# Convolution from the transposed features that the similarity step made, and the up bias as a loaded row

**Profile.** One profiled execution on the slowest core, in us unless ns is written; L12 is line 12 of the kernel. 1 busy time (PEld: TensorE's weight loads), 2 busy tenths in 40 slices (PEclk: granted clock), 3 DMA queues, 4 the chain that ended last, 5 costly groups with the idle time before them and its releaser, 6 DMA issues.

```text
span 1116.6 us, 19980 instructions
## 1 busy us (share of the span) xinstructions
PE 955.3 (86%) x6861; PEld 617.1 (55%) x6861; DVE 646.5 (58%) x1335; ACT 461.9 (41%) x689; POOL 365.1 (33%) x335
## 2 busy tenths in 40 slices
PE   3696599899999999999278885599689999999995
PEld 2453255555665566565145553367356777777774
DVE  6666367559568766965757765487753333333332
ACT  1211565533464333333246774477433333333331
POOL 5700122223333333332047774100222333333322
PEclk9855699999999999999679997699989999999998
DMA  8500222156456776661226654932121222222221
GB/s 273 168 0 1 58 58 58 58 163 192 134 171 187 203 207 204 195 180 38 95 59 205 215 183 134 196 116 75 38 80 25 39 39 39 39 39 41 42 35 19
DMA packets 65628, 120.09 MB, mean 108 GB/s; under 512 B 10195, under 2 KB 35976, under 8 KB 65539
## 3 DMA queue, kind: packets, MB, share of 16 engines
q1 hardware_dynamic: 51139, 95.25, 28.4%
q0 software_dynamic: 14400, 23.60, 10.1%
HBM read 101.91 MB, written 16.91 MB: 106 GB/s over the span
## 4 chain that ended last, share of the span: by engine, by line
PE 39%; issue 28%; POOL 15%; DVE 10%; DMA 4%; ACT 3%; DVEq 0%; POOLq 0%; SPq 0%; ACTq 0%
POOL h L648 11%; PE ps L1695 9%; PE ps L1696 8%; PE ps L1697 8%; PE ps L1690 4%; POOL hT L655 2%; PE ps L2139 2%; PE ps L1758 2%; POOL answers_by_choice L669 1%; PE ps L1999 1%; DVE R L1473 1%; PE ps L1759 1%; PE ps L2092 1%; PE ps L2094 1%; PE ps L2093 1%
## 5 line engine op out<-in xcount | busy, mean ns | idle before, releaser
L648 POOL TENSOR_TENSOR h<-h,R 128x512 f32<-128x512 f32 x96 | 127.5, 1329 | 346.5 <-ACT h L797 273.2
L1695 PE MATMUL ps<-R 128*128 128x512 f16 (+1 forms) x448 | 154.5, 358 | 20.0 <-DVE R L1227 13.2
L1696 PE MATMUL ps<-R 128*128 128x512 f16 (+1 forms) x448 | 154.3, 357 | 0.0
L1697 PE MATMUL ps<-R 128*128 128x512 f16 (+1 forms) x448 | 154.1, 357 | 0.0
L1256 DVE TENSOR_TENSOR h<-ps,h 128x512 f32<-128x512 f32 x96 | 66.3, 690 | 120.7 <-POOL h L648 120.3
L803 ACT ACTIVATE hT<-h 128x512 f16<-128x512 f32 x96 | 60.5, 630 | 175.9 <-DVE h L1256 170.0
L983 ACT ACTIVATE h<-ps,unscale 128x1024 f32<-128x1024 f32 x39 | 43.5, 1116 | 181.4 <-PE ps L1697 181.4
L700 POOL DMA_INDIRECT out_tokens<-ybuf,token x39 | 61.8, 1585 | 165.0 <-DVE ybuf L1670 165.0
L1695 PE MATMUL ps<-R,hT 128*128 x390 | 106.6, 273 | 2.8 <-DVE h L1536 1.2
L1883 PE MATMUL ps<-R,hT 128*128 128x256 f16 x384 | 104.7, 273 | 2.5 <-DVE hT L1260 2.5
L1696 PE MATMUL ps<-R,hT 128*128 x390 | 106.6, 273 | 0.0
(11 more groups left out here) (334 smaller groups left out, 2018.2 us busy)
## 6 DMA issues: line engine op xcount, KB each, us to landing
R<-weights_by_expert SPq DMA_DIRECT2D x192, 128.0 KB, 3.7
R<-in_w SPq DMA_DIRECT2D x46, 512.0 KB, 4.0
spare<-in_w SPq DMA_DIRECT2D x42, 512.0 KB, 4.1
R<-in_wgu SPq DMA_DIRECT2D x32, 192.0 KB, 5.9
R<-in_wd SPq DMA_DIRECT2D x8, 384.0 KB, 6.1
X<-answers_by_choice POOLq DMA_DIRECT2D x6, 512.0 KB, 10.5
X<-in_x SPq DMA_DIRECT2D x4, 512.0 KB, 5.6
R<-in_w2c SPq DMA_DIRECT2D x4, 512.0 KB, 4.3
```

Of the source, the lines that this page charges most:

```text
L648: pool.tensor_tensor(s_gate[:, b], s_gate[:, b], combs[:, n % RING], ALU.mult).then_inc(m_comb, 1)
L1695: nc.tensor.matmul(out, a_hi, w_hi, start=start, stop=False)
L1696: nc.tensor.matmul(out, a_hi, w_lo, start=False, stop=False)
L1697: return nc.tensor.matmul(out, a_lo, w_hi, start=False, stop=stop)
```

**Timings so far.**

- measured, median of 3: 1118.99 us (1118.79 to 1119.82)
- the profiled execution: 1118.32 us, its span 1116.6 us
- busy: PE, DVE, ACT, POOL: 955.3 (86%), 646.5 (58%), 461.9 (41%), 365.1 us (33%)
- VectorE on a tile of the convolution: feature 0.58, residual 0.42, statistics 0.43 us
- VectorE's look at an eighth of the weights: 2.54 us
- ScalarE's GELU of a sparse tile, from PSUM: 1.12 us

**Task.**

```python
# x: (8, 256, 16, 16), 2048 tokens of 256 channels: 16 tiles of 128 tokens
feature = ln_c(x)                                   # over channels
fn = feature / max(norm(feature), 1e-12)
vol = 25 similarities of fn with its shifted self   # a 5x5 window
x = x + relu(concat([feature, vol]) @ conv_w.T + conv_b)
t = t + experts0(ln_t(t))      # 16 experts, 8 chosen, all computed: the dense stage
x = x + experts1(ln_c(x))      # 8 experts, 2 chosen: 39 tiles of slots
# last: 8 experts, 2 chosen (39 tiles of slots), and a shared one
h = gelu(einsum("btd,efd->btef", x, W1) + b1)       # 256 -> 1024: the up bias is b1
y = einsum("btef,edf->bted", h, W2) + b2            # 1024 -> 256
out = SCALE * (shared(x) + sum(y * gates))
```

**Patch.** In the similarity step ScalarE copies each image's transposed unit features out of PSUM in f32 as well (fnT32) and they are kept. The convolution takes them from there: TensorE makes the product of the unit features in one half of a bank and that of the similarities and the bias in the other; ScalarE multiplies the first by the length of each token's feature, and VectorE adds the second, rectifies and adds to X. Four banks are used in turn. The feature of a tile on VectorE, its transposes and their copy are gone. Five of the eight looks at the weights come ahead of the tiles, and the norm, rows, transposes and logits of the first lot, and the scales and first splits, stand among tiles 5 to 15. The loops of the first two steps are unrolled. In the sparse stage the bias products are gone; SyncE loads the expert's row of the bias to all partitions (512 KB a tile, two buffers in the place of X), VectorE makes unscale x PSUM + bias into SBUF, and ScalarE takes the GELU in place.

```diff
-        conv_w = spare[:, 0:KC * C].rearrange("p (k n) -> p k n", k=KC)
-        vol_w = spare[0:OFFSETS + 1, KC * C:(KC + 1) * C]
+        conv_weights = R[:, n_scratch + TOKENS // 8 * 9:n_scratch + TOKENS // 2 * 3]
+        conv_w = conv_weights[:, 0:KC * C].rearrange("p (k n) -> p k n", k=KC)
+        vol_w = conv_weights[0:OFFSETS + 1, KC * C:(KC + 1) * C]
...
-        volT = carve(o, TOKENS); o += TOKENS
+        volT = carve(n_scratch + TOKENS // 2 * 3, TOKENS); o += TOKENS
+        fnT32 = carve(n_scratch + TOKENS // 2 * 5, KC * TOKENS).rearrange("p (b k n) -> p b k n", b=IMAGES, k=KC)
         fn2 = carve(o, 4 * C).rearrange("p (b i c) -> p b i c", b=2, i=2); o += 4 * C
-        volcur = carve(o, 2 * P)[0:32].rearrange("p (b n) -> p b n", b=2)
+
+        conv_own = fn2.rearrange("p b i c -> p (b i) c")
...
+            def bias_load(t):
+
+                if t >= 2:
+                    sp.wait_ge(g_act, SLOT_TILES + t - 1)
+                e = sp.value_load(tmap[0:1, t:t + 1], min_val=0, max_val=E1 - 1)
+                sp.dma_start(bias_rows[:, t % 2], b1_d[bass.ds(e, 1)].broadcast_to((P, FD))).then_inc(bias_in[t % 2], 16)
+
+            sp.wait_ge(r_done[1], 1)
+            for t in range(2):
+                bias_load(t)
             out_store(LOTS - 1)
+            for t in range(2, SLOT_TILES):
+                bias_load(t)
...
-            def image(b, p, first=False):
+            nc.scalar.activation(lt[1][:], lt[3][:], ACT.Sqrt, scale=float(C)).then_inc(std_ok, 1)
+
+            def image(b, p):
                 act.wait_ge(fnT_ok, b + 1)
-                if not first:
+                nc.scalar.activation(fnT32[:, b], ps[:, 4 + 2 * p, :].rearrange("p (k n) -> p k n", k=KC), ACT.Copy)
+                if b >= 2:
                     act.wait_ge(gram_ok, b - 1)
                 nc.scalar.activation(padT[:, p, 0, :, PAD * COLS:(PAD + ROWS) * COLS],
                                      ps[:, 4 + 2 * p, :].rearrange("p (k n) -> p k n", k=KC), ACT.Copy, scale=FEATURE_SCALE).then_inc(pad_high, 1)
 
-            for b in range(2):
-                image(b, b, True)
-            with act.Fori(1, IMAGES // 2) as m:
-                for p in range(2):
-                    image(m * 2 + p, p)
-            act.wait_ge(vol_ok, 1)
+            for b in range(IMAGES):
+                image(b, b % 2)
...
+                act.wait_ge(vol_ok, half + 1)
...
-            def feature_T(t, b, first=False):
-                if not first:
-                    act.wait_ge(conv_ok, t - 1)
-                nc.scalar.activation(volcur[0:OFFSETS, b], volT[0:OFFSETS, bass.ts(t, P)], ACT.Copy)
-                act.wait_ge(fT_ok, t + 1)
-                nc.scalar.activation(hT[:, b, 0:KC, :], ps[:, 4 + 2 * b, 0:KC * P].rearrange("p (k n) -> p k n", k=KC), ACT.Copy).then_inc(fT_out, 1)
-
-            for t in range(2):
-                feature_T(t, t, True)
-            with act.Fori(1, TILES // 2) as m:
-                for b in range(2):
-                    feature_T(m * 2 + b, b)
-
-
-            std()
+            def own_part(t):
+
+                act.wait_ge(conv_ok, t + 1)
+                if t >= 4:
+                    act.wait_ge(x1_ok, t - 3)
+                nc.scalar.activation(conv_own[:, t % 4], ps[:, t % 4, 0:C], ACT.Copy, scale=length[:, t:t + 1]).then_inc(own_ok, 1)
+
+            def root(i, lo, hi, turn):
+
+                nc.scalar.activation(lt[3][:, 0:1], scaled_eps[:, 0:1], ACT.Sqrt)
+                act.wait_ge(moments_ok, turn)
+                nc.scalar.activation(lt[0][:, lo:hi], moments[:, lo:hi, 1], ACT.Sqrt, scale=1 / TOKEN_SCALE ** 2, bias=scaled_eps[:, i:i + 1]).then_inc(root_ok, 1)
...
-            act.wait_ge(conv_ok, TILES)
+            for t in range(LOT + 1):
+                own_part(t)
+            root(1, 0, LOT, 1)
+            own_part(5)
             for t in range(2):
                 rows_hi(0, t)
+            own_part(6)
+            own_part(7)
             for t in range(LOT):
                 rows_home(0, t, xnT[:, 0, :, :, t * P:(t + 1) * P], (6, 4)[t % 2])
                 if t + 2 < LOT:
                     rows_hi(0, t + 2)
+                own_part(8 + t)
+            for t in range(12, TILES):
+                own_part(t)
             act.wait_ge(scales0_ok, 1)
             for j in range(SPLIT_AHEAD):
                 weights_hi(j)
             softmax0(0)
+            root(1, LOT, TILES, 2)
             comb_rows(0)
...
             def gelu_wide(t):
-                act.wait_ge(g_up, SLOT_TILES + t + 1)
-                if t >= 2:
-                    act.wait_ge(g_hT, SLOT_TILES + t - 1)
-                elif t == 0:
-                    act.wait_ge(s_gate_ok, SHARED_STEPS)
+                act.wait_ge(g_act, SLOT_TILES + t + 1)
                 b = t % 2
-                nc.scalar.activation(h[:, b, :], ps[:, 2 * b:2 * b + 2, :].rearrange("p j n -> p (j n)"), ACT.Gelu_apprx_tanh,
-                                     scale=unscale[:, 0:1]).then_inc(g_h, 1)
+                nc.scalar.activation(h[:, b, :], h[:, b, :], ACT.Gelu_apprx_tanh).then_inc(g_h, 1)
...
+            def look0(m):
+
+                dve.wait_ge(w0_in[m >= PAIRS - 3], 80 * (3 if m >= PAIRS - 3 else PAIRS - 3))
+                nc.vector.tensor_reduce(peaks0[:, m * 9:(m + 1) * 9], regQ[:, m * W0:(m + 1) * W0].rearrange("p (b n) -> p b n", n=C), AX.X, ALU.max,
+                                        apply_absolute_value=True).then_inc(dv, 1)
+                step[0] += 1
+
+            def peaks0_in():
+
+                dve.wait_ge(dv, step[0])
+                by_block = peaks0.rearrange("p (j b) -> p j b", b=9)
+                nc.vector.tensor_reduce(peak0[:, 0:1], by_block[:, :, 0:6], AX.XY, ALU.max)
+                nc.vector.tensor_reduce(peak0[:, 1:2], by_block[:, :, 6:9], AX.XY, ALU.max).then_inc(peak_ok, 1)
+
+            def residual(t):
+
+                both = conv_own[:, t % 4]
+                dve.wait_ge(own_ok, t + 1)
+                link(nc.vector.tensor_tensor(both, both, ps[:, t % 4, C:2 * C], ALU.add))
+                nc.vector.scalar_tensor_tensor(out=X[:, t, :], in0=both, scalar=0.0, in1=X[:, t, :], op0=ALU.max, op1=ALU.add).then_inc(x1_ok, 1)
+                dve.wait_ge(x1_ok, t + 1)
+                tile_stats(t).then_inc(stats, 1)
...
-            def tile_feature(t, b, first=False):
-                if not first:
-                    dve.wait_ge(fT_ok, t - 1)
-                x = X[:, t, :] if isinstance(t, int) else at(X, t)
-                nc.vector.tensor_scalar(xcur[:, b], x, mean[:, bass.ds(t, 1)], rstd[:, bass.ds(t, 1)], ALU.subtract, ALU.mult).then_inc(f_ok, 1)
-
-            def residual(t, b):
-                x = X[:, t, :] if isinstance(t, int) else at(X, t)
-                dve.wait_ge(conv_ok, t + 1)
-                nc.vector.scalar_tensor_tensor(out=x, in0=ps[:, b, 0:C], scalar=0.0, in1=x, op0=ALU.max, op1=ALU.add).then_inc(x1_ok, 1)
-                dve.wait_ge(x1_ok, t + 1)
-                nc.vector.bn_stats(st[:, t, :] if isinstance(t, int) else at(st, t), x).then_inc(stats, 1)
-
-            for t in range(2):
-                tile_feature(t, t, True)
-
-
             dve.wait_ge(small_in, 16 * 11)
             nc.vector.tensor_reduce(peak_b[:], bias_f[:, 0:FD], AX.X, ALU.max, apply_absolute_value=True).then_inc(bias_peak, 1)
-            dve.wait_ge(w0_in, 80 * PAIRS)
-
-            with dve.Fori(0, TILES // 2 - 1) as m:
-                for b in range(2):
-                    tile_feature(m * 2 + (2 + b), b)
-                    residual(m * 2 + b, b)
-
-                nc.vector.tensor_reduce(peaks0[:, bass.ds(m * 9, 9)],
-                                        regQ[:, bass.ds(m * W0, W0)].rearrange("p (b n) -> p b n", n=C), AX.X, ALU.max,
-                                        apply_absolute_value=True).then_inc(dv, 1)
-            step[0] += TILES // 2 - 1
-            for t in range(TILES - 2, TILES):
-                residual(t, t % 2)
-            nc.vector.tensor_reduce(peaks0[:, 9 * (PAIRS - 1):9 * PAIRS], regQ[:, n_0 - W0:n_0].rearrange("p (b n) -> p b n", n=C),
-                                    AX.X, ALU.max, apply_absolute_value=True).then_inc(dv, 1)
-            step[0] += 1
-            dve.wait_ge(dv, step[0])
-            by_block = peaks0.rearrange("p (j b) -> p j b", b=9)
-            nc.vector.tensor_reduce(peak0[:, 0:1], by_block[:, :, 0:6], AX.XY, ALU.max)
-            nc.vector.tensor_reduce(peak0[:, 1:2], by_block[:, :, 6:9], AX.XY, ALU.max).then_inc(peak_ok, 1)
+            for m in range(PAIRS - 3):
+                look0(m)
...
-            norm(1, LN_EPS)
-            link(nc.vector.tensor_scalar(rstd_s[:], rstd[:], TOKEN_SCALE, None, ALU.mult))
-            widen(1, 5, 2, peak0_T)
-            nc.vector.scalar_tensor_tensor(out=shift_s[:], in0=mean[:], scalar=-1.0, in1=rstd_s[:], op0=ALU.mult, op1=ALU.mult).then_inc(normed_ok[0], 1)
+            for t in range(LOT + 1):
+                residual(t)
```

(178 more changed lines are left out.)

47 lines of the change are left out of this document (3 added, 44 removed).

**Forecast.** The prediction took TensorE or VectorE to set the pace in both places. It summed 1119 - 17 (sparse stage) + 1 (first tile) - 19 (convolution) = 1084, said 1085 us for an extra copy per image, range 1077 to 1098.

**Outcome.** Run time went down by 2.4%.

The changed kernel took 1092.89 us (median of 4, 1091.83 to 1095.14) beside 1119.4 us for the kernel before in the same runs (1118.79 to 1121.08): ratio 0.9763, 95% interval 0.9744 to 0.9782, so 26.5 us faster. The prediction was 1085 us, range 1077 to 1098. The profiled execution took 1093.14 us, its span is 1091.4 us.

The account below looks back on a forecast made before the run.

Parts of the forecast that it names:

- The bias products leave the path, the bias step stays hidden: Sparse stage: tile falls from 6.87 to about 6.44 us, 17 us off over 39 tiles; VectorE's new 1.28 us stays hidden.
- One microsecond given back at the first tile: Sparse stage: 1 us is added back for the first tile, whose bias may come late.
- VectorE becomes the limit of the convolution: Convolution: five looks, then 16 residuals, three looks and the moved work on VectorE, the latter together about 50 us.
- The dense stage starts near 100 us, 19 us earlier: Convolution to dense stage: work from the 21 us after the last product moves among the tiles; start near 100, not 119.5.
- The feared other side, a longer sparse tile: Sparse stage: bias step stretches a tile to 7.4 us, costing 21 us; time about 1130 us; chance of slower 0.04.

**Why the time fell by 26.5 us, and why by less than predicted.**

**Main cause.** Two gains. In the sparse stage TensorE was the limit (busy 239.65 of 240 us at full clock before), and a tile fell from 6.87 to 6.43 us when two bias products left it: with that part alone the kernel took 1107.24 us (ratio 0.9895), 11.6 us less. By subtraction the other 15 us belong to the rest of the change, in the main the convolution, which was not run alone. In the profiles, the way from the first convolution product (before: the first transpose) to the first dense product fell from 78.2 to 64.1 us. With the steps of the first four tiles of tokens (the first lot) put back behind the tiles it took 68.0 us, and this splits the 14.1 us. The tiles themselves took 50.5 us there instead of 58.0 before, since each costs TensorE 3.15 us at the lower clock level without the feature's transposes: 7.5 us. From the end of the tiles to the dense stage it was 17.5 instead of 20.2 us, 1.6 of the difference up to the transpose of the largest weights (no look stands at the end any more) and 1.1 in the shorter norm: 2.7 us. And the steps now run among the tiles: 3.9 us (put back, the kernel took 1097.89 us instead of 1092.89). Of the 14.1 us 2.6 were lost by a later start, so the dense stage began 11.5 us earlier. With 11.9 us in the sparse stage and 1.8 between the two stages this is the 25.2 us between the profiles; the medians are 26.5 us apart.

**The bias products leave the path, the bias step stays hidden: right.** The period fell by 0.44 us, the new step took 1.28 us, and the load of 512 KB (3.9 us from issue to landing) never set the pace: each of VectorE's 39 bias steps waited last for the up product. Over 36 periods of the steady state that is 247.1 - 231.4 = 15.7 us.

**One microsecond given back at the first tile: the term was mis-sized.** About 3 us went in the first two tiles (13.6 us from the stage's first copy of rows to tile 2's up product, 10.8 before; 3.5 us until the steady state), and not for the bias row, as the prediction had it. So the stage gained 11.9 us, where 16 were forecast. VectorE copies the rows of tile t + 1 after it adds the bias of tile t. In the steady state TensorE has other work then; at the start it has none and waited 1.0 us longer at each of tiles 1 and 2 (2.23 and 1.38 us for 1.25 and 0.37). And eight of tile 1's twelve up products ran at some 0.43 us from start to start instead of 0.22, at the lower level of 1.2 GHz, 1.7 us more; the missing bias products of two tiles take 0.9 us off. When VectorE copied the rows first, both waits fell by 1.0 us and tile 2's up product came 1.9 us sooner, so for the waits the cause is shown. For the clock it is not: seven to nine slow products were there as well, now in tile 0. All seven profiles with the loaded bias row have 7 to 15 such products of 0.58 us or more in the first two tiles, the kernel before has none, and why is open.

**VectorE becomes the limit of the convolution: wrong.** The prediction summed some 50 us of VectorE's work from the end of its first looks. Measured from there (48.4 us) to the first dense product VectorE was busy 39.3 us, so this sum was 11 us too large, and by the prediction's own 3.15 us a tile TensorE needed as long as that sum (50.4 us). From 50 to 75 us TensorE was busy 25.00 us and VectorE 12.9. The tiles are 16 x 3.15 = 50.4 us at a granted clock of 0.50 (1.2 GHz). With the transposes and logits of the first lot among them, and 1.7 us of waits, they took 55.2 us in the kernel with the residuals first, whose clock stayed at 0.50; here they took 54.7, from 43.9 to 98.6 us. Only after a short rise of the clock near 73 us did VectorE hold TensorE up, for 5.9 us, and that was about what the rise had won. Cutting the three looks among the tiles from 2.54 to 0.28 us shortened the way to the dense stage by 0.6 us only.

**The dense stage starts near 100 us, 19 us earlier: wrong, it started at 107.95, 11.5 us earlier.** The step that failed is that the moved work would lie beside the tiles. The last of it did not: ScalarE's first split of the weights stands behind its part of tile 15, at 98.98 us, and VectorE's own splits stood ahead of the residuals of tiles 13 to 15. The dense stage waits for both. With the residuals ahead of the splits it started at 103.24 us, and the kernel took 1086.65 us (ratio 0.9708). That this is within 2 us of the predicted time is in part chance, as the dense start was still 3 us late and the sparse stage short of its forecast by some 4 us. The other part is a late start: TensorE stood 3.3 us inside the neighbourhood sums, and the first convolution product came 2.6 us later than the first transpose had. In a profile with the same TensorE code there, but without this gap, it came at 41.33 us and the dense stage 2.1 us sooner.

**The feared other side, a longer sparse tile: did not happen.** The row loads raised the DMA traffic in the steady state of this stage from 38 to 116 GB/s; the period fell as forecast.

**Open.** The changed kernel's profile wins another 2.8 us in the stage of the first sparse experts (123.3 us for 126.0), which the change does not touch, and lost 1.0 us elsewhere between the dense start and the sparse stage; the clock in its first 20 us was 0.81 there and 0.66 before. That length, from first gather to last scatter, varied between 123.2 and 127.5 us in the profiles of kernels with the same code there, so no gain is claimed for it. Why TensorE's clock was low from the first tile or the second in all kernels with the kept features is open, and so are the gap inside the neighbourhood sums, which one kernel with the same TensorE code did not show, and what the unrolled loops add or cost on VectorE and ScalarE. With only the sparse stage changed the clock fell near 44 us as well, in the profile of the kernel before near 50 us.

**What to carry to other kernels.**

When work is moved among other work, ask of each in-order engine what stands behind an operation that waits: here three short residuals (1.3 us each) stood behind splits that another engine could not yet feed, and 4.7 us of the start, some 6 us of the whole, hung on their order. Decide which engine limits a stretch by adding up each engine's work at the clock that the stretch is granted, not only the work of the engine that gets more. And take a single wait or a slow stretch from one profile with care: a wait of 5.9 us was 1.0 us or nothing in four others, where TensorE had not run ahead at the faster clock, and a run of slow products that was gone from one tile turned up in the tile before it.

**What the runs showed of the hardware.**

- TensorE's clock stayed at its lower level through work without a gap: 0.50 from 50 to 75 us in five kernels with the kept features, busy 25.00 of 25 us in each, nearly all of it f32 products (0.56 in the changed kernel). In the dense stage, the f16 products took 0.63 us a piece at first and 0.38 from 113.46 us on. The Trainium skill, "TensorE: Matmul & The Clock Gate", section "Part 1: The HAM clock gate (the "warmup" mystery)", says that the throttled state is the default and that activity releases it. The f16 products agree; the stretch of f32 products differs, and the measurement decides. That the f32 form is the reason was not tried, and f32 products can run at the higher level: in the kernel before the first tiles did, from 42 to 50 us.
- Three f32 products of 256 columns (two of 128 input rows, one of 26) take 3.15 us at 1.2 GHz and 1.70 us at the higher level (41.82 to 43.52 us, the first tile of the kernel with the loop rolled). The Trainium skill, "FP8 and Floating Point Precision", section "TensorE Precision Notes", counts 4 passes for true FP32. With the column rate of this trace at that clock (0.43 us from start to start for an f16 product of 512 columns) and that page's count an estimate is 3 x 4 x 256 columns, 2.56 us. The measured 3.15 us lie above it; what makes the rest was not tried.
- A row of 4 KB loaded to 128 partitions (512 KB) landed in 3.9 us (median of 39), as fast as 512 KB of plain weights. DMA issues of the changed kernel (KB each, median us to landing):

```profile
R<-in_w SPq DMA_DIRECT2D x46, 512.0 KB, 3.9
...
X<-in_b SPq DMA_DIRECT2D x39, 512.0 KB, 3.9
```

- The 3.3 us in which TensorE waited for nothing shown, 120 products into the neighbourhood sums, was there in some profiles and not in others, with the same TensorE code (there in the changed kernel, absent when only VectorE's order of two steps in the sparse stage was changed). With such a gap of 2.2 to 3.3 us the first tile came between 41.6 and 43.9 us, without it at 41.3 and 41.8 us.
